# Writing out the 32 attention steps of a fused block, and moving some products and transposes of its recurrence

## The chip, the cores and the metric

The kernel runs on one core of a Trainium2 chip, as one launch. The metric is the device time of that launch in microseconds (us), the median of several runs.

## The reference, cut to what matters

The block takes `x` (8 x 512 x 256) and a condition vector, and runs four parts one after the other. A mixture of experts feeds an attention with relative positions (8 heads of 128, 512 positions, batch 8), whose output is added to `x`. The result goes through a recurrence of 512 steps with four gates, and what that gives goes through a layer that picks one of 8 experts for each position, and is added again.

```python
# attention, per batch b and head h
attn     = (Q + rel_embed_bias) @ K.T
attn_pos = relative_shift((Q + rel_pos_bias) @ rel_k.T)
a        = softmax(attn + attn_pos);  out = (a @ V) @ w_out + b_out
...
# recurrence, 512 steps, one after the other
def step(carry, xw_t):
    prev_h, prev_c = carry
    a = xw_t + prev_h @ Wh
    i, f, o = sigmoid(a[:, :H]), sigmoid(a[:, H:2*H]), sigmoid(a[:, 2*H:3*H])
    g = tanh(a[:, 3*H:])
    next_c = f * prev_c + i * g
    next_h = o * tanh(next_c)
    return ((next_h, next_c), next_h)
...
x = x + attention(mixture(x, cond))
x = x + ffn(recurrence(x, cond))        # ffn: one of 8 experts for each position
```

## The kernel before, in words

The kernel has three stages in order of time: the mixture, the attention, and the recurrence with the expert layer woven into it. Each engine has its own instruction list, and semaphores tie the lists together.

**Attention.** Heads go in 4 pairs (`hp`), batches one at a time. One step (`Step(hp, bb, odd)`) handles one batch of one pair, so there are 4 x 8 = 32 steps. In every step TensorE projects q and k, projects the output of the step before, makes the scores, the products with the distance keys (`dist_ps`), the values, and transposes the probabilities (L918). The first step of a pair also makes the distance keys of that pair: 16 products `bank<-pos,raw_rel`. ScalarE and VectorE take each product out of PSUM as a high and a low part. The distances go to DRAM and come back skewed, on SyncE's queue. `steps` sets the order: the first two steps are written out, then comes a loop over `bb` of two steps a turn for pair 0, and then a loop over `hp` whose body is two steps written out and an inner loop over `bb` of two steps a turn. TensorE, ScalarE, VectorE and SyncE each run these loops on their own; GpSimd has a loop of its own over all 32 steps, which the change leaves alone. In the loops the values waited for and some addresses are worked out from loop counters by register instructions.

`Step.__init__` tells the first steps of a pair by `isinstance(bb, int)`, as `bb` is a number only where a step is written out.

**Recurrence.** 512 steps `T`, in 32 groups (`sub`) of `SB = 16` steps `i`, all written out already. Weights and hidden state are split into a high and a low half (`whh`, `whl`; `hs` part 0 and 1), so each gate needs three sorts of small products. VectorE writes the high half of the hidden state (L1711, `hi_ready`), then the hidden state (L1713) and its low half (L1715, `lo_ready`). TensorE's `step` puts the input share of each gate into its bank (L1381, L1375), waits for `hi_ready`, makes the products that need only the high half, waits for `lo_ready`, and makes the rest. Every gate has an own semaphore:

```python
pe.wait_ge(hi_ready, T + 1)
products(f_ps, whl, 0, slot, 0, 2, False)     # 4 products
products(i_ps, whl, 0, slot, 4, 6, False)     # 4
products(g_ps, whl, 0, slot, 2, 4, False)     # 4
pe.wait_ge(lo_ready, T + 1)
high_halves(i_ps, slot, 4, 6)                 # 4, then i_full
```

then 8 products of f (`f_full`), 8 of g (`g_full`, the candidate), and the share and 12 products of o (`o_full`). ScalarE takes, in this order, sigmoid of f (L1537), sigmoid of i (L1540), tanh of g (L1543), sigmoid of o (L1546), tanh of the cell (L1549), and keeps the cell (L1550). VectorE first adds the halves of i (L1699), then multiplies f by the old cell (L1704), then makes the new cell by a scan (L1707), which waits for three increments of `update_ready` a step: sigmoid of i, tanh of g and f times old cell.

After the products of o TensorE does side work, `side`: the products of the expert layer (`ffn_ps`, two a step, one in steps 3, 7, 11 and 15), the input shares of the next group (by `SHARES`, none in steps 14 and 15), the router's products in step 0, and once in a group the transposes of x1 (`turn_x1`, two products L1429), in step `TURN_AT = 14` and ahead of that step's expert products. ScalarE copies them to `acc` (L1524) in its own `side` of the same step. The router of the next group uses the same bank after that copy.

Of the kernel before, what the change touches and what calls it, by code (L numbers as in the profile page):

```python
# [14 lines left out]
B, L, D = 8, 512, 256  # L15
# [9 lines left out]
class Scope:  # L25


    def __init__(self, nc, ctx, sem_ctx=None):
        self.nc, self.ctx, self.sem_ctx = nc, ctx, sem_ctx or ctx
# [558 lines left out]
PAIRS = HEADS // 2  # L588
# [11 lines left out]
REL = ["rel0", "rel1", "rel2", "rel3"]  # L600
REL_FIRST = ["begin0", "begin1", "begin2", "begin3"]
# [6 lines left out]
class Step:  # L608
# [3 lines left out]


    def __init__(self, hp, bb, odd, leave_out=(), before=None):
        self.pair_start = isinstance(bb, int)
        self.rel = [] if not self.pair_start or odd else REL_FIRST if isinstance(hp, int) and hp == 0 else REL
        names = self.rel + EVEN + ODD
        self.items = [n for n in names if n not in leave_out]
        self.hp, self.bb, self.odd = hp, bb, odd
        self.g, self.m = B * hp + 2 * bb + odd, B // 2 * hp + bb  # L620
        self.b = 2 * bb + odd
        self.before = before if before is not None else EVEN + ODD
# [34 lines left out]
def attention(nc, block, sem_ctx, wqkvo, wrel, qbias, context, skew, ahead):  # L657
# [16 lines left out]
    with ExitStack() as ctx:  # L674
        s = Scope(nc, ctx, sem_ctx)
        part = s.sb("part", [P, 2, 2, KD, L], F32R)
# [65 lines left out]
        def steps(eng, step, finish):  # L742

            step(step0)
            step(step1)
            with eng.Fori(1, B // 2) as bb:
                step(Step(0, bb, 0))
                step(Step(0, bb, 1))
            with eng.Fori(1, PAIRS) as hp:
                step(Step(hp, 0, 0))  # L750
                step(Step(hp, 0, 1))
                with eng.Fori(1, B // 2) as bb:
                    step(Step(hp, bb, 0))
                    step(Step(hp, bb, 1))
            finish(after)
# [3 lines left out]
        def _(sp):  # L759
# [46 lines left out]
            load_part(1, 1)  # L806
            sp.nop().then_inc(pair_in, 48)
            steps(sp, step, lambda at: None)
            for i in range(2):
                sp.wait_ge(part_in[i], 16 * (PAIRS * B // 2 + 1))  # L810
# [387 lines left out]
SB = 16  # L1198
SUBS = L // SB
# [4 lines left out]
CHUNK = 512  # L1204
STORES = 24
GATE_STEPS = 11
TURN_AT = 14
SHARES = [0, 3, 3, 6, 3, 3, 3, 6, 3, 3, 3, 6, 3, 3, 0, 0]
OWN, SPAN, APART = 3 * B, 9 * B, 4 * B
HALF = D // 2  # L1210
# [27 lines left out]
def recurrence(nc, ahead, x1, out):  # L1238
# [16 lines left out]
    with ExitStack() as ctx:  # L1255
        s = Scope(nc, ctx)
        wxh, wxl, whh, whl, wrh, wrl = ahead.wxh, ahead.wxl, ahead.whh, ahead.whl, ahead.wrh, ahead.wrl
# [15 lines left out]
        f_ps, g_ps, i_ps, o_ps, rx_ps = (s.ps(n) for n in ("f_ps", "g_ps", "i_ps", "o_ps", "rx_ps"))  # L1273
# [44 lines left out]
        def turns(eng, body):  # L1318

            for u in range(SUBS // 2):  # L1320
                body(u, first=(u == 0), last=(u == SUBS // 2 - 1))

        def share_step(n):

            return next(i for i in range(SB) if n < sum(SHARES[:i + 1]))
# [5 lines left out]
        @block.sync  # L1331
        def _(sp):
            sp.dma_start(weh[:, :, :], ahead.experts16[0].rearrange("k p n -> p k n")).then_inc(experts_in, 16)
            sp.dma_start(wel[:, :, :], ahead.experts16[1].rearrange("k p n -> p k n")).then_inc(experts_in, 16)
            sp.wait_ge(rows_clear, 1)
            sp.dma_start(rows[0:2, :], ahead.rows16).then_inc(experts_in, 16)
            for par in range(2):
                sp.nop().then_inc(out_sent[par], 16)
            with sp.Fori(0, SUBS // 2) as u:
                for odd in range(2):  # L1340
                    m, par = 2 * u + odd, 1 - odd
                    sp.wait_ge(acc_step, 16 * m + 24)
                    dst = out[:, bass.ds(SB * m, SB), :].rearrange("b t d -> t b d")
                    sp.dma_start(dst, acc[:, par, :]).then_inc(out_sent[par], 16)
            for par in range(2):
                sp.wait_ge(out_sent[par], 16 + 16 * SUBS // 2)

        @block.tensor
        def _(pe):
            def products(bank, w, part, slot, g0, g1, stop):  # L1350

                first = max(slot - 3, 0)
                for g in range(g0, g1):
                    at = OWN + SPAN * (g - g0) - B * (slot - first)
                    for k in range(KD):
                        mm = pe.matmul(bank[:, at:at + 4 * B], w[:, k, g * P:(g + 1) * P],  # L1356
                                       hs[:, k, part, first * B:(first + 4) * B], start=False, stop=stop,
                                       skip_group_check=True)
                return mm
# [51 lines left out]
            def route(m, par):  # L1411
                n = 0
                pe.wait_ge(acc_init, m + 2)
                if m < SUBS - 1:
                    pe.wait_ge(share_done, GC * m + GC + 2)
                for part, w in ((0, wrh), (1, wrh), (0, wrl)):
                    for k in range(KD):
                        mm = pe.matmul(rx_ps[:, 0:8], hidden(par, part, k), w[:, k, :], start=(n == 0), stop=(n == 5))
                        n += 1
                mm.then_inc(routed, 1)  # L1420
# [25 lines left out]
            def side(sub, par, i, routing, sharing):  # L1446
                m = sub - 1
                if routing and i == 0:
                    if isinstance(sub, int) and sub == 1:
                        pe.wait_ge(experts_in, 48)  # L1450
                    route(m, par)
                if i == TURN_AT and sub < SUBS:
                    turn_x1(sub)
                if routing:
                    expert_pair(m, par, i // 4, 2 * (i % 4), min(2 * (i % 4) + 2, 7))
                if sharing:
                    for n in range(6 * GC):
                        if share_step(n) == i:
                            share_term(sub + 1, n)

            def step(sub, par, i, routing, sharing):
                T, slot = SB * sub + i, (SB * par + i - 1) % RING
                if i == 0:
                    pe.wait_ge(now_done, GC * sub + GC)
                pe.wait_ge(update_ready, 3 * T + 3)
                put_share_halves(par, i, i_ps, 4, 6)
                if T == 0:
                    pe.wait_ge(clear, 2)
                else:
                    pe.wait_ge(tanh_done, T)  # L1470
                put_share(par, i, g_ps, 2, 4)
                if T:
                    pe.wait_ge(cell_kept, T)
                put_share(par, i, f_ps, 0, 2)
                pe.wait_ge(hi_ready, T + 1)
                products(f_ps, whl, 0, slot, 0, 2, False)
                products(i_ps, whl, 0, slot, 4, 6, False)
                products(g_ps, whl, 0, slot, 2, 4, False)
                pe.wait_ge(lo_ready, T + 1)
                high_halves(i_ps, slot, 4, 6).then_inc(i_full, 1)  # L1480
                products(f_ps, whh, 0, slot, 0, 2, False)
                products(f_ps, whh, 1, slot, 0, 2, True).then_inc(f_full, 1)
                products(g_ps, whh, 0, slot, 2, 4, False)
                products(g_ps, whh, 1, slot, 2, 4, True).then_inc(g_full, 1)
                pe.wait_ge(o_done, T + 1)
                put_share(par, i, o_ps, 6, 8)
                products(o_ps, whl, 0, slot, 6, 8, False)
                products(o_ps, whh, 0, slot, 6, 8, False)
                products(o_ps, whh, 1, slot, 6, 8, True).then_inc(o_full, 1)
                side(sub, par, i, routing, sharing)  # L1490
# [14 lines left out]
        def _(act):  # L1505
# [12 lines left out]
            def side(u, par, i, routing, sharing):  # L1518
                sub = 2 * u + par
                m = sub - 1  # L1520
                if i == TURN_AT and sub < SUBS:
                    act.wait_ge(xt_full, sub + 1)
                    act.wait_ge(out_sent[1 - par], 16 * u + 16)
                    act.copy(acc[:, 1 - par, :], rx_ps[:, 0:D]).then_inc(acc_init, 1)  # L1524
                if routing and i == 1:
                    act.wait_ge(gate_step, GATE_STEPS * m + 3)
                    act.activation(sig_p[:, :], zexp[:, :], ACT.Sigmoid).then_inc(sig_done, 1)
                    act.activation(sig_n[:, :], zexp[:, :], ACT.Sigmoid, scale=-1.0).then_inc(sig_done, 1)
                if sharing:
                    for c in range(GC):  # L1530
                        if share_step(6 * c + 5) == i:
                            take_share(sub + 1, c)
# [335 lines left out]
```

## Time and profile before

| | |
|---|---|
| median of 3 runs | 2637.37 us (2631.76 to 2637.8) |
| profiled execution | 2637.94 us, its span 2636.1 us |
| TensorE matmul busy | 2588.9 us, 98% of the span |
| VectorE, ScalarE, GpSimd busy | 1826.7, 1409.9, 652.9 us |
| granted TensorE clock, mean | 0.998 |
| stages by the trace | mixture to about 545 us, attention to about 1637 us, recurrence from about 1646 us |

Busy time of TensorE is the time in which a matmul record is open; the records overlap, so what tells its pace is the distance from one start to the next. "Idle before" stands in square brackets behind a row, with what released the instruction; "issue" is idle time for which the profile shows no other engine's work. In a table of stretches the columns are the stretch, then the busy time and the number of instructions of each engine, the granted clock, the DMA share and GB/s.

### The profile page before, as it was taken

Reading aid. Unit: us, or ns where it says so; the run is one execution under the profiler, and the core shown is the slowest. Engines: PE = TensorE matmul, PEld = TensorE weight load, DVE = VectorE, ACT = ScalarE, POOL = GpSimd, SP = SyncE. Lnnn points to the kernel's source line nnn. Section 1 sums busy time; section 2 is a strip of 40 time slices with the busy share of each in tenths; the row PEclk is TensorE's granted clock in tenths of the full one; section 3 lists DMA queues with packets and bytes.
Section 4 is the critical chain, followed back from the end, with each engine's and each line's share of the span. In section 5 each row is a group of like instructions: output and inputs, shape, how many; then the busy total and the mean of one; then the engine's idle time right before and its main releaser. Section 6 shows DMA issues by size and latency. Waiting matters only on the chain. (4 is left out here: it accounts for less than half of the span.)

```text
span 2636.1 us, 95876 instructions
## 1 busy us (share of the span) xinstructions
PE 2588.9 (98%) x37206; PEld 2245.8 (85%) x37206; DVE 1826.7 (69%) x6081; ACT 1409.9 (53%) x5238; POOL 652.9 (25%) x1009
## 2 busy tenths in 40 slices
PE   7999999999999999999999998999999999999999
PEld 6888888878888888788888887888888888888887
DVE  6676677757666666666666666677777777777776
ACT  4555555555555555555555555455555555555453
POOL 0142234512222222122222222222222222222220
PEclk9999999999999999999999999999999999999999
DMA  5443344246554555455545554000000000000000
GB/s 178 145 135 128 128 147 151 100 163 200 179 175 158 196 178 179 133 192 181 179 149 195 178 179 154 4 10 9 8 8 8 8 9 10 8 8 8 8 8 12
DMA packets 129628, 277.30 MB, mean 105 GB/s; under 512 B 17958, under 2 KB 45862, under 8 KB 123144
## 3 DMA queue, kind: packets, MB, share of 16 engines
q1 hardware_dynamic: 124584, 253.27, 29.5%
q0 software_dynamic: 3584, 14.70, 1.4%
q8 instruction: 255, 4.18, 0.7%
q10 hardware_dynamic: 1088, 4.19, 0.4%
q14 instruction: 117, 0.96, 0.1%
HBM read 173.55 MB, written 98.57 MB: 103 GB/s over the span
## 5 line engine op out<-in xcount | busy, mean ns | idle before, releaser
L1067 POOL TENSOR_TENSOR prob<-prob,rinv 128x512 f32<-128x512 f32 x256 | 259.6, 1040 | 817.8 <-DVE rinv L1113 816.0
L1537 ACT ACTIVATE f_ps<-f_ps 128x16 f32<-128x16 f32 x512 | 86.0, 168 | 350.0 <-PE f_ps L1356 350.0
L1003 ACT ACTIVATE prob<-prob,nmax 128x512 f32<-128x512 f32 x256 | 184.5, 721 | 162.3 <-DVE nmax L1105 162.3
L1120 DVE COPY dist<-dist_ps 128x320 f32<-128x320 f32 x256 | 124.9, 488 | 121.4 <-PE dist_ps L819 120.9
L1583 POOL TENSOR_TENSOR now<-share,now 128x128 f16<-128x128 f32 x248 | 106.0, 427 | 343.7 <-DVE hs L1715 203.2
L1356 PE MATMUL f_ps<-hs,whh 128*128 128x32 f16 x4096 | 180.0, 176 | 0.0
L1356 PE MATMUL g_ps<-hs,whh 128*128 128x32 f16 x4096 | 179.7, 176 | 0.0
L1356 PE MATMUL o_ps<-hs,whh 128*128 128x32 f16 x4096 | 179.7, 176 | 0.0
L1690 DVE SCALAR_TENSOR_TENSOR acc<-ffn_ps,pick,acc 128x128 f32<-128x128 f32 x512 | 173.7, 341 | 1.8 <-PE ffn_ps L1442 1.6
L1105 DVE CUSTOM_DVE_ANT_0 prob<-bank,prob 128x512 f32<-128x512 f32 x256 | 169.8, 685 | 2.5 <-DMA prob<-skew 1.6
L1442 PE MATMUL ffn_ps<-weh,hs 128*128 128x512 f16 x512 | 171.0, 377 | 0.0
L1011 ACT COPY dist<-dist_ps 128x320 f32<-128x320 f32 x256 | 108.6, 424 | 112.1 <-PE dist_ps L819 109.8
L819 PE MATMUL bank<-part,wh 128*128 128x512 f32 x512 | 165.0, 403 | 0.4 <-DVE rel_l L1087 0.4
L497 DVE TENSOR_TENSOR h_lo<-gelu,h_hi 128x512 fp32r<-128x512 f32 x192 | 139.5, 765 | 37.1 <-ACT h_hi L365 36.6
L819 PE MATMUL dist_ps<-rel_h,qp_h 128*128 128x320 f32 x512 | 160.1, 313 | 3.4 <-DVE dist L1120 1.6
L1704 DVE TENSOR_TENSOR addends<-f_ps,old_cell 128x16 f32<-128x16 f32 x512 | 89.7, 175 | 103.1 <-ACT f_ps L1537 103.0
L1087 DVE TENSOR_TENSOR pt_l<-bank,pt_h 128x512 fp32r<-128x512 f32 x256 | 158.4, 680 | 0.5 <-ACT pt_h L988 0.5
L819 PE MATMUL dist_ps<-rel_h,qp_l 128*128 128x320 f32 x512 | 158.1, 309 | 0.0
L819 PE MATMUL dist_ps<-rel_l,qp_h 128*128 128x320 f32 x512 | 158.1, 309 | 0.0
L1711 DVE TENSOR_TENSOR hs<-out_gate,o_ps 128x16 f16<-128x16 f32 x512 | 87.5, 171 | 100.7 <-ACT o_ps L1549 96.5
L362 ACT ACTIVATE gelu<-h_ps,bias 128x512 f32<-128x512 f32 x192 | 132.2, 689 | 37.6 <-DVE h_lo L497 18.8
L336 PE MATMUL y_ps<-h_hi,w2h 128*128 128x512 f32 x384 | 150.4, 392 | 0.0
(248 smaller groups left out, 8597.1 us busy)
## 6 DMA issues: line engine op xcount, KB each, us to landing
skew<-dist SPq DMA_DIRECT2D x256, 320.0 KB, 2.8
prob<-skew SPq DMA_DIRECT2D x256, 256.0 KB, 3.0
raw<-in_w_dram SPq DMA_DIRECT2D x46, 1024.0 KB, 5.1
part<-context SPq DMA_DIRECT2D x34, 1024.0 KB, 5.3
context<-split POOLq DMA_DIRECT2D x8, 1024.0 KB, 5.0
raw_w<-in_wqkvo_dram SPq DMA_DIRECT2D x5, 1024.0 KB, 7.6
x_raw<-in_xT_dram SPq DMA_DIRECT2D x9, 512.0 KB, 5.4
x<-in_xT_dram ACTq DMA_DIRECT2D x4, 1024.0 KB, 11.1
```

Of the source, the lines that this page charges most:

```text
L336: mm = pe.matmul(y_ps[oc][:, :], w2[:, c, oc * P:(oc + 1) * P], h[:, c, :], start=(c == 0 and n == 0), stop=(c == KH - 1 and n == 2))
L362: act.activation(g[:, oc % GELUS, :], h_ps[oc % GELUS][:, :], ACT.Gelu_apprx_tanh, bias=bias[:, at, oc:oc + 1]).then_inc(gelu_done, 1)
L497: dve.tensor_tensor(h_lo[:, oc, :], g[:, oc % GELUS, :], h_hi[:, oc, :].bitcast(F32), ALU.subtract).then_inc(lo_done, 1)
L819: mm = pe.matmul(out, a, x, start=start and i == 0, stop=stop and i == len(terms) - 1)
L1003: act.activation(prob[:, i, :], prob[:, i, :], ACT.Exp, scale=-1.0, bias=nmax[:, i:i + 1], accum_out=total[:, i:i + 1]).then_inc(exp_done, 1)
L1067: pool.tensor_tensor(prob[:, i, :], prob[:, i, :], rinv[:, i:i + 1].to_broadcast([P, L]), ALU.mult).then_inc(prob_done, 1)
L1087: dve.tensor_tensor(lo, view(banks[BANK[name]][:, :]), hi.bitcast(F32), ALU.subtract).then_inc(freed, 1)
L1105: dve.tensor_tensor_reduce(out=prob[:, i, :], in0=banks[BANK[f"s{slot}.{q}"]][:, :], in1=prob[:, i, :], scale=-1.0, scalar=3.0e38, op0=ALU ...
L1120: dve.tensor_copy(dist[:, q, HALF_WIN:WIN], dist_ps[1][:, 0:HALF_WIN]).then_inc(dist_right, 1)
L1356: mm = pe.matmul(bank[:, at:at + 4 * B], w[:, k, g * P:(g + 1) * P], hs[:, k, part, first * B:(first + 4) * B], start=False, stop=stop, sk ...
L1442: mm = pe.matmul(bank[:, :], hidden(par, part, k), w[:, k, cols], start=False, stop=(n == 6))
L1690: dve.scalar_tensor_tensor(out=acc[:, buf, cols], in0=ffn_ps[n // 4 % 2][:, (e % 2) * D + HALF * half: (e % 2) * D + HALF * (half + 1)], s ...
```

## The change

Three things are changed. `steps` becomes plain loops of the program that writes the kernel, so all 32 attention steps are written out for four engines and no loop or register is left there. In the recurrence two products of the candidate gate (those of `g = 3` with the low weights) move behind the products of f, and two products of f (those of `g = 0`, high weights and high half) move ahead of the wait for `lo_ready` in their place; `skip` only sets the columns for a part of a gate. The transposes of x1 and ScalarE's copy of them move from step 14 to step 15 of each group but the last, where they stay in step 14.

```diff
     def __init__(self, hp, bb, odd, leave_out=(), before=None):
-        self.pair_start = isinstance(bb, int)
-        self.rel = [] if not self.pair_start or odd else REL_FIRST if isinstance(hp, int) and hp == 0 else REL
+        self.pair_start = bb == 0
+        self.rel = [] if not self.pair_start or odd else REL_FIRST if hp == 0 else REL
...
             step(step0)
             step(step1)
-            with eng.Fori(1, B // 2) as bb:
+            for bb in range(1, B // 2):
                 step(Step(0, bb, 0))
                 step(Step(0, bb, 1))
-            with eng.Fori(1, PAIRS) as hp:
-                step(Step(hp, 0, 0))
-                step(Step(hp, 0, 1))
-                with eng.Fori(1, B // 2) as bb:
+            for hp in range(1, PAIRS):
+                for bb in range(B // 2):
                     step(Step(hp, bb, 0))
                     step(Step(hp, bb, 1))
             finish(after)
...
-TURN_AT = 14
...
+        def turn_step(sub):
+
+            return SB - 1 if sub < SUBS - 1 else SB - 2
...
-            def products(bank, w, part, slot, g0, g1, stop):
+            def products(bank, w, part, slot, g0, g1, stop, skip=0):
 
                 first = max(slot - 3, 0)
                 for g in range(g0, g1):
-                    at = OWN + SPAN * (g - g0) - B * (slot - first)
+                    at = OWN + SPAN * (g - g0 + skip) - B * (slot - first)
...
-                if i == TURN_AT and sub < SUBS:
+                if sub < SUBS and i == turn_step(sub):
                     turn_x1(sub)
...
                 products(i_ps, whl, 0, slot, 4, 6, False)
-                products(g_ps, whl, 0, slot, 2, 4, False)
+                products(g_ps, whl, 0, slot, 2, 3, False)
+                products(f_ps, whh, 0, slot, 0, 1, False)
                 pe.wait_ge(lo_ready, T + 1)
                 high_halves(i_ps, slot, 4, 6).then_inc(i_full, 1)
-                products(f_ps, whh, 0, slot, 0, 2, False)
+                products(f_ps, whh, 0, slot, 1, 2, False, 1)
                 products(f_ps, whh, 1, slot, 0, 2, True).then_inc(f_full, 1)
+                products(g_ps, whl, 0, slot, 3, 4, False, 1)
                 products(g_ps, whh, 0, slot, 2, 4, False)
                 products(g_ps, whh, 1, slot, 2, 4, True).then_inc(g_full, 1)
...
-                if i == TURN_AT and sub < SUBS:
+                if sub < SUBS and i == turn_step(sub):
                     act.wait_ge(xt_full, sub + 1)
                     act.wait_ge(out_sent[1 - par], 16 * u + 16)
                     act.copy(acc[:, 1 - par, :], rx_ps[:, 0:D]).then_inc(acc_init, 1)
```

## Rows read from the trace of the kernel before

**Rows 1.** Busy time by stretch: two attention steps, and 32 recurrence steps.
```profile
885.00:950.00 65.00, 65.00 (x376) 57.90 (x374) 45.29 (x103) 38.08 (x84) 15.88 (x17) 1.00 0.55 179
...
1700.00:1760.80 60.80, 60.51 (x1800) 53.73 (x1797) 43.18 (x246) 30.50 (x212) 15.53 (x40) 1.00 0.04 9
```

**Rows 2.** TensorE's transposes L918: ns min/median/max, first and last start.
```profile
L918 PE MATMUL bank<-ident,prob x64: 270/273/273, 872.7 to 923.4; 128*128 128x128 f32 x64
...
L918 PE MATMUL bank<-ident,prob x64: 270/273/273, 938.3 to 988.8; 128*128 128x128 f32 x64
```

**Rows 3.** TensorE's timeline (start, us) from pair 0 to pair 1.
```profile
800.60 1.91 PE L918 MATMUL bank<-ident,prob 128*128 128x128 f32 x16
...
809.68 0.40 PE L819 MATMUL bank<-part,wl 128*128 128x512 f32 x1
```

**Rows 4.** TensorE's timeline from pair 1 to pair 2.
```profile
1068.69 1.91 PE L918 MATMUL bank<-ident,prob 128*128 128x128 f32 x16
1075.52 10.01 PE L819 MATMUL bank<-pos,raw_rel 96*128 96x512 f32 x16 [4.92 <-issue]
...
1085.83 0.39 PE L819 MATMUL bank<-part,wl 128*128 128x512 f32 x1
```

**Rows 5.** TensorE's timeline from pair 2 to pair 3.
```profile
1344.82 1.91 PE L918 MATMUL bank<-ident,prob 128*128 128x128 f32 x16
...
1354.61 0.39 PE L819 MATMUL bank<-part,wl 128*128 128x512 f32 x1
```

**Rows 6.** ScalarE's first row after each of the last two pair boundaries.
```profile
1075.33 0.63 ACT L982 ACTIVATE wh<-raw_w 128x512 fp32r<-128x512 f32 x1 [3.90 <-issue]
...
1350.14 0.63 ACT L982 ACTIVATE wh<-raw_w 128x512 fp32r<-128x512 f32 x1 [2.58 <-issue]
```

**Rows 7.** Busy time by stretch, after the boundary to pair 2.
```profile
1074.50:1081.30 6.80, 5.79 (x7) 2.52 (x8) 2.78 (x4) 2.16 (x3) 0.00 (x0) 0.50 0.62 201
```

**Rows 8.** TensorE's timeline of the recurrence, around one step.
```profile
2004.60 0.35 PE L1356 MATMUL f_ps<-hs,whh 128*128 128x32 f16 x8
...
2004.80 0.35 PE L1356 MATMUL g_ps<-hs,whh 128*128 128x32 f16 x8
...
2006.02 0.19 PE L1375 MATMUL f_ps<-now,ident 128*128 128x16 f16 x2
...
2006.09 0.27 PE L1356 MATMUL f_ps<-hs,whl 128*128 128x32 f16 x4
```

**Rows 9.** ScalarE's and VectorE's timeline of the same step.
```profile
2005.18 0.17 ACT L1543 ACTIVATE g_ps<-g_ps 128x16 f32<-128x16 f32 x1
2005.18 0.17 DVE L1704 TENSOR_TENSOR addends<-f_ps,old_cell 128x16 f32<-128x16 f32 x1 [0.20 <-ACT f_ps L1537]
...
2005.39 0.23 DVE L1707 TENSOR_TENSOR_SCAN f_ps<-g_ps,addends 128x32 f32<-128x32 f32 x1
```

**Rows 10.** Durations over all steps: L1543 by its line, L1704 in the page's groups.
```profile
L1543 ACT ACTIVATE g_ps<-g_ps x512: 168/168/182, 1645.7 to 2622.9; 128x16 f32<-128x16 f32 x171
...
L1704 DVE TENSOR_TENSOR addends<-f_ps,old_cell 128x16 f32<-128x16 f32 x512 | 89.7, 175 | 103.1 <-ACT f_ps L1537 103.0
```

**Rows 11.** VectorE's timeline: the high halves of steps 13, 14 and 15.
```profile
1977.17 0.17 DVE L1711 TENSOR_TENSOR hs<-out_gate,o_ps 128x16 f16<-128x16 f32 x1 [0.23 <-ACT o_ps L1549]
...
1979.08 0.17 DVE L1711 TENSOR_TENSOR hs<-out_gate,o_ps 128x16 f16<-128x16 f32 x1 [0.23 <-ACT o_ps L1549]
...
1981.05 0.17 DVE L1711 TENSOR_TENSOR hs<-out_gate,o_ps 128x16 f16<-128x16 f32 x1 [0.23 <-ACT o_ps L1549]
```

**Rows 12.** TensorE's timeline: parts of the side work of steps 14 and 15.
```profile
1978.57 0.42 PE L1429 MATMUL rx_ps<-ident,xt 128*128 128x128 f32 x2
1978.82 0.38 PE L1442 MATMUL ffn_ps<-weh,hs 128*128 128x512 f16 x1
...
1980.53 0.38 PE L1442 MATMUL ffn_ps<-wel,hs 128*128 128x512 f16 x1
...
1981.07 0.21 PE L1375 MATMUL g_ps<-now,ident 128*128 128x16 f16 x2
```

## The prediction

> **What bounds the kernel now.** I read the busy times by stretch first. In the attention TensorE is busy for all 65.00 us of two steps, VectorE for only 45.29, and in the recurrence TensorE is busy 60.51 of 60.80 us [rows 1]. That alone can't tell a full engine from a chain whose gaps are filled, so I went on to the timelines.
>
> In the attention the starts on TensorE follow each other at the pace of the products, turn after turn. The transposes L918 of one turn of the inner loop end their starts at 923.4, those of the next at 988.8 us: 65.4 us for two steps [rows 2]. There TensorE's own work is the bound. The reader is to look for where this pace breaks, and that is at the pair boundaries [rows 3 to 5].
>
> In the recurrence the pace is 1.91 us a step and set by the chain through all engines, not by TensorE: the high half of the hidden state is written at 1977.17 and again at 1979.08 [rows 11], and side work of unequal size lies in these steps. The chain is: high half, 32 products up to the last of g, tanh of g, scan, tanh of the cell, high half. One step of 16 is longer, 1979.08 to 1981.05 [rows 11].
>
> **The change part by part.** The sum is made against the profiled execution, 2637.94 us with a span of 2636.1; it lies 0.6 us above the median of the three runs shown, so both give the same answer.
>
> *Loops written out, pair boundaries.* From the start of the last transposes of a pair to the first product with `wl` of the next, TensorE takes 809.68 - 800.60 = 9.08 us at the first boundary [rows 3], 1085.83 - 1068.69 = 17.14 us at the second [rows 4] and 1354.61 - 1344.82 = 9.79 us at the third [rows 5]. The instructions are the same each time. What differs is how the engine comes to them: at the first boundary it falls out of a loop into the next code, at the other two it goes back to the top of the loop over `hp`. At the second TensorE sits idle for 4.92 us with "issue" as the reason [rows 4], and ScalarE for 3.90; at the third ScalarE sits idle for 2.58 us [rows 6] while TensorE still has its 16 distance-key products to make, so only a remainder shows. I read this as the wait for instructions after a far jump back. The idle time costs a second time: right after it the granted clock is 0.50, the lower level of 1.2 GHz, for 6.8 us [rows 7], which doubles the distance-key products; this holds the rest of the 17.14 - 9.08 = 8.06 us. Written out, there is no jump, and I take the first boundary's 9.08 us for all three: 8.06 + 0.71 = 8.77 us less. Bounds: nothing of it if the stall isn't due to the jump (rival below), 8.8 if it is.
>
> *Loops written out, inside a pair.* The jump back of the inner loop is passed in the 65.4 us above without a gap of its own [rows 2]. The register instructions in front of waits lie in the sequencers, beside products that already fill TensorE; on the other engines they lie in idle time. What can be gained is where TensorE hangs on a wait with such instructions queued behind it. The row nearest to it is the spread of the loop's turns, 938.3 - 872.7 = 65.6 and 988.8 - 923.4 = 65.4 us by first and last start [rows 2]: 0.2 us a turn, 12 turns, at most 2.4 us. I take 0.4, as most of that spread is waits that stay. A loss is possible too: code that was loaded once and run again must now be loaded for each step, beside a DMA load of 0.55 [rows 1]. But the stretches from 872.7 to 923.4 us are the first turn of the body of `hp`, so code that had not run before, and they keep the pace of the next turn to 0.2 us [rows 2]. I take 0 for it. SyncE's queue issues the same transfers in the same order; GpSimd's list isn't touched.
>
> The Trainium skill, "Runtime: NRT & Kernel Launch", section "Instruction fetch mechanics", says that instructions stream in by sequential prefetch and that a taken branch whose target isn't in the window on the chip stalls for the fetch. By that rule alone each far jump back would cost the same, 2 x 8.06 = 16.1 us instead of 8.77. The trace agrees for the second boundary, and at the third it shows the stall on ScalarE, hidden behind products; the rows decide for 8.77.
>
> *Two products of g and two of f change places.* Ahead of `lo_ready` there are still 12 products, and from there to the last product of g still 20, so `i_full` and `g_full` come when they came. Only `f_full` comes earlier, by two products. Eight products take 2004.80 - 2004.60 = 0.20 us [rows 8], so two are 0.05 us. What is late next? f times old cell and tanh of g both start at 2005.18 [rows 9]; the one takes 175 ns and the other 168 [rows 10], and the scan starts behind both at 2005.39 [rows 9]. So the product with the old cell is the last to arrive, but by 7 ns. Moved 50 ns ahead it hands over to tanh of g, and the step gains 7 ns and what hides in the rounding of the starts, together between 0 and 17 ns. I take 9 ns: 512 x 0.009 = 4.6 us (0 to 8.7). The shorter step must still hold TensorE's work: in a step with a full load of side work the two shares of f start at 2006.02, would be through at 2006.07 at 0.025 a product, and the first product on the new state starts at 2006.09 [rows 8]. There are 0.02 us of room, more than the 9 ns asked.
>
> *Transposes from step 14 to step 15.* The transposes take 1978.82 - 1978.57 = 0.25 us of TensorE ahead of two expert products [rows 12], and this overfills step 14: the next high half comes after 1.97 instead of 1.91 us [rows 11]. Step 15 has one expert product at 1980.53 and then nothing until the share of g at 1981.07, which waits for ScalarE [rows 12]. An expert product takes 0.22 us (two in 1978.82 to 1979.25, by their pace), so transposes and product end at 1980.53 + 0.25 + 0.22 = 1981.00, and the share of i behind them needs 0.03: it fits, by 0.04. ScalarE's copy follows its own cell copy and is long done before its next sigmoid of f, and the router waits for it only after the next 32 products. So step 14 sheds 0.06 us in the 30 groups that have expert work and a moved transpose: 1.7 us (0 to 1.9).
>
> *Sum.* 8.8 + 0.4 + 4.6 + 1.7 = 15.5 us. 2637.9 - 15.5 = 2622.4 us.
>
> **The rivals.**
>
> *A. The exchange of products gives nothing.* If the scan in truth is let go by tanh of g already (the starts are equal to 0.01 us, and the durations differ by less than that), or if TensorE's 0.02 us of room is used up elsewhere, the step stays at 1.91. For it: how close the two are. Against: 175 is over 168 in all steps' mean [rows 10]. Then 2622.4 + 4.6 = 2627.0 us.
>
> *B. The stall at pair 2 wasn't the jump.* A DMA hold-up at that moment would starve every engine of instructions and data alike, loop or not, and may come back wherever new code is loaded. For it: the third boundary has the same jump and TensorE doesn't stop there [rows 5]. Against: both boundaries with a jump show ScalarE idle for "issue" [rows 6]. If one such stall stays, 2622.4 + 8.1 = 2630.5 us.
>
> *C. Slower: instruction loading falls behind in the written-out attention.* 24 of the 32 steps lose code that was on the chip already. A stall costs what it did at the second boundary, 4.92 us idle and the half clock after it, 8.06 us. It decides (over 0.3%, 7.9 us slower than before) from three such stalls on top of the lost gain: 15.5 + 7.9 = 23.4, or 1 us in each of 24 steps. With three: 2622.4 + 24.2 = 2646.6 us. Against it is the first turn of rows 2, and the recurrence, which gets through 1800 products in 60.80 us of straight code against 376 in 65 us here [rows 1], though with a DMA share of 0.04.
>
> *D. More than summed.* The waits inside a pair give the full 2.4 us and the exchange 17 ns a step: 2622.4 - 2.0 - 4.1 = 2616.3 us.
>
> **How the numbers follow.** Forecast 0.62, A 0.16, B 0.10, D 0.07, C 0.05. The predicted time is 2622.4 us; its own range, with the rounding of the chain, is 2619 to 2625. The range for 8 in 10 takes in D and A and reaches to B's edge: 2616 to 2630. What a measurement of this kernel can tell from no change is about 0.3%, 7.9 us, so faster begins below 2629.5. The forecast, A and D lie there, and a few parts of B if its stall is smaller: 0.86. Within 0.3% are the rest of B and a mild C: 0.10. Slower: 0.04.
>
> **What the profile after would show.** From the last transposes of a pair to the next `wl` product about 9.1 us at all three boundaries, no "issue" idle on TensorE and a clock of 1.00 through the attention. The high halves 1.899 us apart and the one after step 14 the same. f times old cell starting 0.05 us earlier against the high half before it, tanh of g not, and the scan following tanh of g. The transposes behind the o products of step 15, with the share of g still at its place. I would be wrong with "issue" idle on TensorE inside pairs, with the scan at its old distance from the last g product, or with a step 15 that has become the long one.

## The result, and the profile after

The changed kernel takes 2622.38 us in the median of 4 runs (2621.67 to 2623.17), the kernel before 2637.59 us (2631.76 to 2638.92): a ratio of 0.994, with a 95% interval of 0.9925 to 0.9956. The forecast was 2622.4. The profiled execution took 2622.41 us with a span of 2620.6, so 15.5 us less than the profiled execution before.

TensorE's timeline of the changed kernel, at the boundaries from pair 0 to 1, 1 to 2 and 2 to 3 (L916 and L817 are the L918 and L819 of before):

```profile
801.10 1.91 PE L916 MATMUL bank<-ident,prob 128*128 128x128 f32 x16
...
810.16 0.39 PE L817 MATMUL bank<-part,wl 128*128 128x512 f32 x1
...
1068.88 1.91 PE L916 MATMUL bank<-ident,prob 128*128 128x128 f32 x16
1070.62 7.03 PE L817 MATMUL bank<-pos,raw_rel 96*128 96x512 f32 x16
...
1077.96 0.40 PE L817 MATMUL bank<-part,wl 128*128 128x512 f32 x1
...
1336.65 1.91 PE L916 MATMUL bank<-ident,prob 128*128 128x128 f32 x16
...
1345.73 0.40 PE L817 MATMUL bank<-part,wl 128*128 128x512 f32 x1
```

From the transposes to the first `wl` product it is 9.06, 9.08 and 9.08 us, against 9.08, 17.14 and 9.79 [rows 3 to 5]. The idle time of 4.92 us is gone, and the 16 distance-key products take 7.03 us, not 10.01 [rows 4]. Inside a pair there is a little more: from the last transposes of pair 0 to those of pair 1 it is 1068.88 - 801.10 = 267.78 us, against 268.09 [rows 3, 4], and about the same, 0.30 us, is gained in pair 2, once the 8.06 us of its boundary are taken out [rows 4, 5].

Busy time and granted clock by stretch (columns as in the rows of before): two attention steps, the boundary to pair 2, and three short stretches, in the first attention step, between attention and recurrence, and early in the recurrence:

```profile
876.00:941.00 65.00, 65.00 (x376) 57.86 (x376) 45.72 (x105) 38.27 (x85) 16.24 (x16) 1.00 0.62 205
1063.00:1083.00 20.00, 20.00 (x103) 15.17 (x102) 13.69 (x29) 12.00 (x25) 4.04 (x4) 1.00 0.52 171
...
556.30:559.70 3.40, 3.40 (x13) 3.14 (x14) 0.86 (x2) 0.85 (x2) 0.00 (x0) 0.51 0.29 116
1631.50:1634.90 3.40, 2.95 (x29) 2.29 (x27) 1.40 (x4) 1.47 (x4) 0.00 (x0) 0.50 1.02 417
...
1665.70:1669.10 3.40, 3.40 (x85) 2.74 (x81) 2.10 (x14) 1.95 (x13) 0.79 (x2) 0.50 0.02 5
```

TensorE is busy through the boundary at full clock. The last three rows show something that the prediction had not: stretches with the lower clock, where the kernel before had the full one in its profile. A fourth lies at 1638.4 us, at the start of the recurrence. Ahead of the one at 1665.7 TensorE had been busy for 8.97 of the 10 us from 1655 to 1665, and the two recurrence steps there take 1.97 and 2.27 us.

VectorE's timeline of the recurrence after, steps 13 to 0 of the next group (L1707 is f times old cell, L1710 the scan, L1714 the high half), and ScalarE's tanh of g:

```profile
1968.03 0.17 DVE L1707 TENSOR_TENSOR addends<-f_ps,old_cell 128x16 f32<-128x16 f32 x1 [0.15 <-ACT f_ps L1540]
1968.28 0.23 DVE L1710 TENSOR_TENSOR_SCAN f_ps<-g_ps,addends 128x32 f32<-128x32 f32 x1
1968.74 0.17 DVE L1714 TENSOR_TENSOR hs<-out_gate,o_ps 128x16 f16<-128x16 f32 x1 [0.23 <-ACT o_ps L1552]
...
1970.64 0.17 DVE L1714 TENSOR_TENSOR hs<-out_gate,o_ps 128x16 f16<-128x16 f32 x1 [0.23 <-ACT o_ps L1552]
...
1972.54 0.17 DVE L1714 TENSOR_TENSOR hs<-out_gate,o_ps 128x16 f16<-128x16 f32 x1
```
```profile
1968.08 0.17 ACT L1546 ACTIVATE g_ps<-g_ps 128x16 f32<-128x16 f32 x1
```

f times old cell now starts 0.05 us ahead of tanh of g (1968.03 and 1968.08; before both at 2005.18 [rows 9]), waits, and the scan follows tanh of g: 1968.28 against 1968.08 + 0.17. The high halves are 1.90 us apart, also behind step 14 (1968.74 to 1970.64), where it was 1.97 [rows 11].

TensorE's timeline of step 15 after, with the transposes in it, and the start of the next step:

```profile
1970.13 0.42 PE L1430 MATMUL rx_ps<-ident,xt 128*128 128x128 f32 x2
1970.39 0.38 PE L1443 MATMUL ffn_ps<-wel,hs 128*128 128x512 f16 x1
1970.60 0.18 PE L1382 MATMUL i_ps<-now,ident 128*128 128x32 f16 x1
1970.66 0.21 PE L1376 MATMUL g_ps<-now,ident 128*128 128x16 f16 x2
```

Transposes and expert product end at 1970.60; the share of g starts at 1970.66, when ScalarE lets it go. It fits, as worked out ahead, by some hundredths.

### The profile page after: what moved, and what is told of

Its sections match the earlier page's. It is cut to its first block and busy times, and to the rows that moved or that the text cites. A ratio compares the mean times of both kernels' runs of the same rounds, so it can differ in the third digit from the quotient of the medians.

```text
span 2620.6 us, 92391 instructions
## 1 busy us (share of the span) xinstructions
PE 2585.3 (99%) x37206; PEld 2243.9 (86%) x37206; DVE 1826.3 (70%) x6081; ACT 1430.5 (55%) x5238; POOL 655.3 (25%) x1009
## 5 line engine op out<-in xcount | busy, mean ns | idle before, releaser
L1357 PE MATMUL f_ps<-hs,whh 128*128 128x32 f16 x4096 | 231.5, 176 | 0.0
L1357 PE MATMUL g_ps<-hs,whl 128*128 128x32 f16 x2048 | 205.9, 176 | 0.0
L1357 PEld LDWEIGHTS f_ps<-hs,whh 128*128 128x128 f16 x4096 | 174.9, 96 | 0.0
L817 PE MATMUL bank<-part,wh 128*128 128x512 f32 x512 | 165.3, 404 | 0.0
L817 PE MATMUL dist_ps<-rel_h,qp_h 128*128 128x320 f32 x512 | 160.3, 313 | 3.3 <-DVE qp_l L1092 1.5
L817 PE MATMUL dist_ps<-rel_h,qp_l 128*128 128x320 f32 x512 | 158.8, 310 | 0.0
L817 PE MATMUL dist_ps<-rel_l,qp_h 128*128 128x320 f32 x512 | 158.7, 310 | 0.0
L1714 DVE TENSOR_TENSOR hs<-out_gate,o_ps 128x16 f16<-128x16 f32 x512 | 87.3, 170 | 100.5 <-ACT o_ps L1552 96.5
```

The source lines that it names most:

```text
L817: mm = pe.matmul(out, a, x, start=start and i == 0, stop=stop and i == len(terms) - 1)
```

## The experiments

The theory: a jump back to the top of the pair loop starves the engines of instructions for a time that differs from run to run; in the recurrence f times old cell was the last to let the scan go, by some ns; and the transposes overfilled step 14. The rivals were a hold-up of the transfers that isn't due to the jump, the short jumps and register instructions as the cost, and the path by tanh of g as the bound already. The kernel before ran beside each of the two sets on their chip: 2640.26 us in the median of 29 runs (2631.29 to 2649.06) and 2639.40 of 17 (2628.87 to 2648.22).

| kernel | median us (runs, lowest to highest) | ratio to before, 95% interval |
|---|---|---|
| loops_only | 2629.04 (7, 2627.25 to 2632.34) | 0.9965, 0.9954 to 0.9977 |
| exchange_only | 2634.92 (10, 2625.8 to 2640.82) | 0.998, 0.9965 to 0.9995 |
| turn_only | 2638.34 (10, 2631.19 to 2642.56) | 0.9994, 0.9981 to 1.0008 |
| pairs_out | 2632.14 (10, 2628.98 to 2635.47) | 0.9974, 0.9962 to 0.9987 |
| jump_kept | 2642.75 (10, 2639.26 to 2644.63) | 1.0015, 1.0 to 1.003 |
| after_again | 2623.15 (6, 2621.26 to 2627.2) | 0.9945, 0.9925 to 0.9965 |
| exchange_four | 2640.24 (1) | |
| f_late | 2653.45 (1) | |

**loops_only**: the attention written out, the recurrence as before.

```diff
-            with eng.Fori(1, B // 2) as bb:
+            for bb in range(1, B // 2):
...
-            with eng.Fori(1, PAIRS) as hp:
+            for hp in range(1, PAIRS):
```

> The attention's 32 steps written out, the recurrence as before. Theory of the jump: the far jumps back and their stalls are gone, so the span falls by the 9.1 us that the attention has lost in the changed kernel, to about 2627 us of span and 2628.6 us, with 9.1 us from the last transposes to the first wl product at all three pair boundaries, and the recurrence step at 1.908 us. Rival, a hold-up of the transfers that has nothing to do with the jump: a stall may still turn up somewhere, 5 us idle and half clock, 2637 us. Rival, instruction loading falls behind: over 2640 us.

Measured 2629.04 us, with a span of 2625.4 in the profiled execution, and 9.07 us at both boundaries that were long before:

```profile
1066.99 1.91 PE L916 MATMUL bank<-ident,prob 128*128 128x128 f32 x16
...
1076.06 0.39 PE L817 MATMUL bank<-part,wl 128*128 128x512 f32 x1
...
1334.86 1.91 PE L916 MATMUL bank<-ident,prob 128*128 128x128 f32 x16
...
1343.93 0.39 PE L817 MATMUL bank<-part,wl 128*128 128x512 f32 x1
```

In 7 runs no time shows a stall elsewhere: the slowest is 2632.34. Against this chip's 2640.26 it is 11.2 us, the largest part of the gain.

**pairs_out** and **jump_kept** part the far jump from the rest. The first writes out only the loop over pairs and keeps the short inner loops; the second is the reverse.

```diff
 # pairs_out
-            with eng.Fori(1, PAIRS) as hp:
+            for hp in range(1, PAIRS):
                 step(Step(hp, 0, 0))
                 step(Step(hp, 0, 1))
                 with eng.Fori(1, B // 2) as bb:
...
 # jump_kept
             with eng.Fori(1, PAIRS) as hp:
-                step(Step(hp, 0, 0))
-                step(Step(hp, 0, 1))
-                with eng.Fori(1, B // 2) as bb:
+                for bb in range(B // 2):
                     step(Step(hp, bb, 0))
                     step(Step(hp, bb, 1))
```

> The loop over pairs is written out, the inner loops over batches stay, recurrence as before. Theory of the far jump: the whole gain of the attention is there, 9.1 us to within 0.5, about 2628.6 us, all boundaries at 9.1 us. Rival, the register instructions and short jumps in front of the waits: only part of it comes, the boundaries change little and the steps inside the pairs keep 65.2 to 65.4 us a turn. Rival, transfers held up on their own: a stall like the one at pair 2 stays somewhere.

> The reverse of pairs_out: all steps of a pair written out, the loop over pairs with its far jump kept, recurrence as before. Theory of the jump: the code of a pair is twice as long, none of its start is left on the chip, and each of the two jumps back can hold TensorE: 17 us at one boundary at least and perhaps at both, 2637 to 2646 us, as slow as the kernel before or slower, with a wide spread of the runs. Rival, short jumps and register instructions are what counts: most of the 9 us of the attention comes, about 2629 us, with a narrow spread.

pairs_out took 2632.14 us. Its long boundaries are gone:

```profile
1070.21 1.91 PE L918 MATMUL bank<-ident,prob 128*128 128x128 f32 x16
...
1079.30 0.40 PE L819 MATMUL bank<-part,wl 128*128 128x512 f32 x1
...
1338.05 1.91 PE L918 MATMUL bank<-ident,prob 128*128 128x128 f32 x16
...
1347.12 0.39 PE L819 MATMUL bank<-part,wl 128*128 128x512 f32 x1
```

9.09 and 9.07 us. The median is 3.5 us above the 2628.6 expected and 3.1 above that of loops_only, with overlapping intervals. The two profiled executions are 4.8 us apart. Of that 1.9 us lie in the first attention step (28.3 us against 26.3) and 1.6 between the last transposes and the recurrence (19.1 against 17.5). At both places pairs_out's profile has a stretch of 3.4 us with the lower clock, at 569.9 and 1621.2 us, and that of loops_only has none. The other attention steps, where the short inner loops are, hold only 0.3 us. jump_kept took 2642.75 us: with every step of a pair written out and only the far jump left, nothing is gained, and TensorE is held at both boundaries.

```profile
1070.39 1.91 PE L916 MATMUL bank<-ident,prob 128*128 128x128 f32 x16
1075.91 8.82 PE L817 MATMUL bank<-pos,raw_rel 96*128 96x512 f32 x16 [3.61 <-issue]
...
1085.04 0.40 PE L817 MATMUL bank<-part,wl 128*128 128x512 f32 x1
...
1343.88 1.91 PE L916 MATMUL bank<-ident,prob 128*128 128x128 f32 x16
1349.32 8.82 PE L817 MATMUL bank<-pos,raw_rel 96*128 96x512 f32 x16 [3.52 <-issue]
...
1358.45 0.39 PE L817 MATMUL bank<-part,wl 128*128 128x512 f32 x1
```

That is 14.65 and 14.57 us where a boundary without a jump takes 9.1. The 17 us at one boundary and the spread that were expected of it didn't come: its 10 runs lie within 5.4 us. That fits a stall of about the same size each time with a body this long, and a wide spread that belongs to the shorter body of the kernel before. So the far jump is the cost, and neither the short jumps nor the register instructions.

What the jump waits for stands in the traces too. L749 is the loop over pairs, and its branch comes three times: two jumps back, then the way out. Its durations in ns (min/median/max) on TensorE's list, in the kernel before, f_late and jump_kept:

```profile
L749 PEldq COMPARE_BRANCH  x3: 67/209/6242, 1068.8 to 1613.7; - x3
...
L749 PEldq COMPARE_BRANCH  x3: 67/209/209, 1068.7 to 1606.1; - x3
...
L749 PEldq COMPARE_BRANCH  x3: 83/5026/5184, 1070.3 to 1617.1; - x3
```

The kernel before has one branch of 6.24 us and one of 0.21, f_late two of 0.21, jump_kept 5.18 and 5.03. The DMA queues of the kernel before (packets, MB, share) from the last transposes to 6.3 us behind them: queue 8 at the second boundary, and the only instruction queue that moves at the third:

```profile
q8 instruction: 2, 0.03, 3.6%
...
q14 instruction: 2, 0.02, 1.2%
```

So at the second boundary two instruction packets of 16 KB come on queue 8 while the branch is open, and at the third none. This holds for all 12 far jumps in the six profiled executions that have them. At seven queue 8 moves and TensorE's branch takes 4.2 to 6.5 us: 6.2 to 6.5 where two packets come while it is open, 4.2 to 5.2 where one comes. At the other five nothing comes on queue 8, and the branch takes 0.21 us. With the long body a packet comes at both jumps. TensorE's stall is the wait for its instructions.

**exchange_only**, **exchange_four**, **f_late** move the arrival of f's products and nothing else.

```diff
 # exchange_four
-                products(g_ps, whl, 0, slot, 2, 4, False)
+                products(f_ps, whh, 0, slot, 0, 2, False)
                 pe.wait_ge(lo_ready, T + 1)
                 high_halves(i_ps, slot, 4, 6).then_inc(i_full, 1)
-                products(f_ps, whh, 0, slot, 0, 2, False)
                 products(f_ps, whh, 1, slot, 0, 2, True).then_inc(f_full, 1)
+                products(g_ps, whl, 0, slot, 2, 4, False)
...
 # f_late
                 products(f_ps, whh, 0, slot, 0, 2, False)
+                products(g_ps, whh, 0, slot, 2, 3, False)
                 products(f_ps, whh, 1, slot, 0, 2, True).then_inc(f_full, 1)
-                products(g_ps, whh, 0, slot, 2, 4, False)
+                products(g_ps, whh, 0, slot, 3, 4, False, 1)
```

exchange_only has the same lines as the change itself.

> Loops as before, transposes as before, only two products of g and two of f change places. Theory: the scan follows tanh of g instead of f times old cell, the step falls from 1.908 to 1.897 us, 512 x 0.011 = 5.6 us less, about 2632 us. Rival (the room on TensorE was made by the moved transposes, or the written-out loops shift the recurrence): step stays at 1.908 us, 2637.5 us.

> Loops and transposes as before; four products of g and four of f change places instead of two and two, so f_full comes 0.10 us earlier. Theory, tanh of g binds: nothing more than with two, the step is 1.897 us, f times old cell starts another 0.05 us earlier and waits. Rival, the path by f still counts: the step falls further, to about 1.85 us.

> The reverse of the exchange: two of g's high products go ahead of f's last four, so f_full comes 0.05 us later than in the kernel before and g_full as before. Theory, f times old cell was the last to arrive by some ns, so all of the delay shows: step 1.958 us, 512 x 0.05 = 26 us more, about 2664 us. Rival, tanh of g was last already: the step grows by less than 0.05 us, to 1.95 or under.

exchange_only took 2634.92 us, 5.3 less than the kernel before beside it. The profiled executions tell more than the times, as a stall at a boundary hides in each single time. VectorE's row for all high halves, with the first and the last start, in the kernel before, exchange_only and f_late:

```profile
L1711 DVE TENSOR_TENSOR hs<-out_gate,o_ps x512: 170/171/173, 1646.5 to 2623.6; 128x16 f16<-128x16 f32 x171
...
L1713 DVE TENSOR_TENSOR hs<-out_gate,o_ps x512: 170/172/173, 1649.2 to 2621.2; 128x16 f16<-128x16 f32 x171
...
L1712 DVE TENSOR_TENSOR hs<-out_gate,o_ps x512: 170/171/173, 1638.9 to 2639.1; 128x16 f16<-128x16 f32 x171
```

That is 977.1, 972.0 and 1000.2 us for the recurrence, and the median step is 1.908, 1.899 and 1.958 us. The exchange alone shortens the step, with the loops and the transposes as before.

VectorE's timeline of exchange_four:

```profile
2003.91 0.17 DVE L1711 TENSOR_TENSOR hs<-out_gate,o_ps 128x16 f16<-128x16 f32 x1 [0.23 <-ACT o_ps L1549]
...
2005.04 0.18 DVE L1704 TENSOR_TENSOR addends<-f_ps,old_cell 128x16 f32<-128x16 f32 x1
2005.34 0.23 DVE L1707 TENSOR_TENSOR_SCAN f_ps<-g_ps,addends 128x32 f32<-128x32 f32 x1
```

and of f_late (lines one further down):

```profile
2004.88 0.17 DVE L1712 TENSOR_TENSOR hs<-out_gate,o_ps 128x16 f16<-128x16 f32 x1 [0.23 <-ACT o_ps L1550]
...
2006.16 0.17 DVE L1705 TENSOR_TENSOR addends<-f_ps,old_cell 128x16 f32<-128x16 f32 x1 [0.25 <-ACT f_ps L1538]
2006.37 0.23 DVE L1708 TENSOR_TENSOR_SCAN f_ps<-g_ps,addends 128x32 f32<-128x32 f32 x1
2006.83 0.17 DVE L1712 TENSOR_TENSOR hs<-out_gate,o_ps 128x16 f16<-128x16 f32 x1 [0.23 <-ACT o_ps L1550]
```

With four exchanged, f times old cell starts 1.13 us after the high half, ends 0.12 us before the scan starts, and the step stays at 1.898 us in the median: nothing beyond the exchange of two. With f 0.05 us late it is the last to arrive, 1.28 us after the high half, and the whole 0.05 us shows in the step: 1.958 us in the median, as expected (the two starts above, rounded, give 1.95). Its one run of 2653.45 us is less than the 2664 expected. Against the profiled execution of the kernel before, the recurrence is 23.1 us longer, and the two far jumps cost 7.8 us less (boundaries of 9.76 and 9.41 us); together that is the 15.5 us between the two.

**turn_only**: only the transposes and their copy moved.

```diff
-                if i == TURN_AT and sub < SUBS:
+                if sub < SUBS and i == turn_step(sub):
                     turn_x1(sub)
```

> Loops and products as before, only the transposes and their copy move from step 14 to step 15. Theory: the step after step 14 falls from 1.965 to 1.908 us in 30 groups, 1.7 us less, about 2636 us, all other steps unchanged. Rival: step 15 becomes the long one (its share of i comes 0.25 us later), 2637.5 us.

The times can't tell 1.7 us (2638.34 against 2640.26, interval across 1). VectorE's high halves in its profile, with the same three steps as in [rows 11]:

```profile
1977.39 0.17 DVE L1715 TENSOR_TENSOR hs<-out_gate,o_ps 128x16 f16<-128x16 f32 x1 [0.23 <-ACT o_ps L1553]
1979.30 0.17 DVE L1715 TENSOR_TENSOR hs<-out_gate,o_ps 128x16 f16<-128x16 f32 x1 [0.23 <-ACT o_ps L1553]
1981.21 0.17 DVE L1715 TENSOR_TENSOR hs<-out_gate,o_ps 128x16 f16<-128x16 f32 x1 [0.23 <-ACT o_ps L1553]
```

1.91 us both times: the long step is gone and step 15 didn't become one. This kernel keeps both loops, and its profile shows that the stall isn't tied to one boundary: here the second boundary takes 1077.21 - 1067.83 = 9.38 us and it is the third that stalls.

```profile
1067.83 1.91 PE L918 MATMUL bank<-ident,prob 128*128 128x128 f32 x16
...
1077.21 0.39 PE L819 MATMUL bank<-part,wl 128*128 128x512 f32 x1
...
1336.25 1.91 PE L918 MATMUL bank<-ident,prob 128*128 128x128 f32 x16
1343.14 9.56 PE L819 MATMUL bank<-pos,raw_rel 96*128 96x512 f32 x16 [4.99 <-issue]
...
1353.01 0.39 PE L819 MATMUL bank<-part,wl 128*128 128x512 f32 x1
```

So each far jump of that code can cost TensorE from 0.3 to about 8 us, and which one does differs between executions. In exchange_four both do, with boundaries of 16.72 and 13.89 us.

**after_again**: the changed kernel, unchanged, on the chip of the second set.

> The changed kernel once more, beside the others on one chip. Theory of the jump: besides its median near 2623 us its runs lie close together, within 5 us, as no far jump is left that stalls by chance, while the kernel before spreads over 15 us or more. Rival, the spread comes from the chip and not from the jumps: both spread alike.

2623.15 us, and 6 runs within 6 us, a little more than the 5 expected, beside 19 us for the 17 runs of the kernel before. The spread goes with the jump of the short body: the kernels without a far jump (after_again, loops_only, pairs_out) spread over 5 to 6.5 us, those with it over 11 to 19, and jump_kept, with the long body, over 5.4.

## Why the prediction was right, and where its terms were off

**Bound and boundaries.** That TensorE's pace bounds the attention held. The term of 8.77 us for the pair boundaries measured 8.77 (17.14 + 9.79 against 9.08 + 9.08). That the far jump is the cause is shown by pairs_out and jump_kept together: the jump alone, kept or removed, keeps or removes the stall. That TensorE then waits for instructions is shown by its branch, open for 6.24 us while instruction packets come, and for 0.21 us where none come. This falls in with the Trainium skill, "Runtime: NRT & Kernel Launch", section "Instruction fetch mechanics": a taken branch out of the window waits for the fetch. The traces agree, with branches of 5.18 and 5.03 us in jump_kept and 6.24 in the kernel before. At the boundary of [rows 5] TensorE had no such wait (0.21 us), and ScalarE had, as the prediction read it. The 0.71 us there come by way of VectorE: it too sat idle on "issue", for 2.72 us, and later TensorE waits 0.44 us for its `rel_l`. The size of the term is in part luck, as it was read from one execution. In the five profiled executions with the short body the two far jumps together cost TensorE 8.8, 8.0, 8.6, 12.4 and 1.0 us (the last is f_late).

**Rival B** spoke of a hold-up that may come without a jump. It is out: in four profiled executions without the far jump (the changed kernel twice, loops_only, pairs_out) no boundary took more than 9.1 us, and in five of the six with it at least one took over 14. The sixth is f_late.

**Inside a pair** the term was mis-sized: 0.4 us was forecast, and 0.3 us for each of two whole pairs was measured, about 1 us in all with pairs 0 and 3.

**Instruction loading** in straight code cost nothing, as taken: 65.00 of 65.00 us busy, and no "issue" idle time on TensorE in the 32 steps. Rival C is out.

**The exchange** did what was forecast, and the size was off: the scan goes with tanh of g now, and the step fell from 1.908 to 1.897 us (medians of the distances between the starts of the high halves), which is 11 ns where 9 were taken, 512 x 0.011 = 5.6 us where 4.6 stood. VectorE's row for all high halves says the same:

```profile
L1714 DVE TENSOR_TENSOR hs<-out_gate,o_ps x512: 170/170/173, 1638.0 to 2608.1; 128x16 f16<-128x16 f32 x171
```

970.1 us, where it was 977.1 before: 7.0 us less. That is about 5.6 and the transposes' 1.7, less some tenths lost in the two early steps with the lower clock. The bounds of 0 and 17 ns held. Rival A is out by exchange_only (1.899 us a step against 1.908); f_late shows that the path by f was the last before, and exchange_four that it isn't now. TensorE's 0.02 us of room sufficed. The rest of the forecast for this part came as well: against the high half, f times old cell starts at 1.181 us in the median where it was 1.234, and tanh of g at 1.230 where it was 1.232.

**The transposes** gave what was forecast, 0.06 us in each group.

**What the sum left out.** With the terms as measured, 8.8 + 1 + 5.6 + 1.7 = 17.1 us should have gone, and 15.5 went. The rest is lost in places the change doesn't touch. From the first distance product of the first attention step to that of the second it is 27.5 us in the changed kernel's profile and 26.7 before. From the last transposes to the first product of the recurrence it is 18.3 us and was 17.5. And the two early recurrence steps are some tenths longer. All three places hold a stretch with the lower clock that the kernel before has not, so the sign "a clock of 1.00 through the attention" did not come in the first step. Between attention and recurrence the ten profiles show that the time goes with the clock: in the four without such a stretch there it is 17.5 to 17.6 us, in the six with one or more 18.2 to 20.5. For the first attention step it is less clear: the three profiles with a stretch near 570 us take 28.1 to 28.4 us, but the others, with or without one near 557, 26.1 to 27.5. Such stretches lie at other places in most profiles; f_late has none between its first 40 us and its end. So the sum met the median to 0.1 us by luck: two terms were too small, a loss of about the same size was not foreseen, and the execution it was read from had jumps of middling cost.

## What to carry to other kernels

Compare the same instructions at each place where they recur: three boundaries of 9.1, 17.1 and 9.8 us with equal work [rows 3 to 5] show a cost that the sums by line hide. Where an outer loop's body is long, write the outer loop out first; the inner loops, whose bodies are short, cost 0.3 us in all here and can stay. The duration of the branch itself and the packets of the instruction queues tell at once whether a jump waits for instructions. Where two paths join within 0.01 us of each other, moving one of them 0.05 us gains only the difference, but moving it the other way loses it all.

## What was not expected of the hardware

The jump's stall differs between executions with the shorter loop body (9.4 to 17.3 us at a boundary) and is steady with the longer one (14.6 us twice). In each case it goes with the instruction packets: none, one or two come while TensorE's branch is open. Why the shorter body's start is sometimes still at hand and sometimes not is open. So is most of the wait: the packets take 0.9 to 2.1 us each, the branch 4.2 to 6.5, and no run here varied the transfers under way at the jump.

After a stall of 2.9 to 5.3 us on TensorE the granted clock went to its lower level, for 6.8 us in the kernel before [rows 7], turn_only and exchange_only, and for 3.4 us at both boundaries of jump_kept. In exchange_four it was 6.8 us at the second boundary and 3.4 at the third. So up to two fifths of the cost of a jump come after TensorE has its instructions again: 8.06 us lost for 4.92 us idle. The clock also fell for short stretches with TensorE busy nine tenths of the time before, as at 1665.7 us of the changed kernel; what sets them off is open.
